# Depthwise convolution, row maximum and 8-bit quantization of a feed-forward layer: work moved between VectorE and ScalarE, fused operations split, a max/min tree replaced by one reduction

### What does this kernel compute?

```python
def act_quant(x):
    scale = 127.0 / clip(max(abs(x), axis=-1), 1e-5)
    return clip(round(x * scale), -128, 127) / scale
h = bit_linear(x, w1)                        # 1024 -> 4096, activations 8-bit, weights in {-1, 0, 1}
h = depthwise_conv1d(h, conv_w, conv_b)      # 3 taps over the sequence, one filter per hidden feature
h = silu(h)
return bit_linear(h, w2)                     # act_quant over the 4096 hidden features, then 4096 -> 1024
```

### What does the change do?

- The centre tap of the convolution with its bias (`vt1`) is done by ScalarE (`Identity` with scale and bias per partition), in place of VectorE. The two other taps and SiLU of chunk `hc - 1` are emitted after the scaling of chunk `hc`.
- In the quantization the conversion to int32 (`iqq`) is done by ScalarE, and VectorE waits for it. The four operations that compare and add in one (`scalar_tensor_tensor`) become a compare (`tensor_scalar`) into a bf16 buffer and an add (`tensor_tensor`), all bf16. The constant -130 goes into the first compare, and the last operation becomes a `tensor_tensor`.
- Both trees become one `reduce_max` of the absolute value, that reads `ubuf` with a stride of one chunk.

```diff
@@ emit_conv_tail (new; called for hc - 1 after the scaling of hc, and once after the loop) @@
+        def emit_conv_tail(i, hc):
+            cpar = hc % 2
+            p.wait("vector", ssm, ss_vt1[(i, hc)])
+            p.op("vector", lambda v, hc=hc, cpar=cpar: v.scalar_tensor_tensor(
+                out=vt2[:, cpar * T1W2:cpar * T1W2 + T1],
+                in0=ubuf[:, hc * T1W2:hc * T1W2 + T1],
+                scalar=cwcol[:, 3 * hc:3 * hc + 1],
+                in1=vt1[:, cpar * T1W2:cpar * T1W2 + T1],
+                op0=ALU.mult, op1=ALU.add))
+            p.op("vector", lambda v, hc=hc, cpar=cpar: v.scalar_tensor_tensor(
+                out=vt1[:, cpar * T1W2:cpar * T1W2 + T1],
+                in0=ubuf[:, hc * T1W2 + 2:hc * T1W2 + 2 + T1],
+                scalar=cwcol[:, 3 * hc + 2:3 * hc + 3],
+                in1=vt2[:, cpar * T1W2:cpar * T1W2 + T1],
+                op0=ALU.mult, op1=ALU.add), inc=vv)
+            ev_conv[(i, hc)] = vv.n
+            p.wait("scalar", vv, ev_conv[(i, hc)])
+            p.op("scalar", lambda sc, hc=hc, cpar=cpar: sc.activation(
+                out=ubuf[:, hc * T1W2 + 1:hc * T1W2 + 1 + T1],
+                in_=vt1[:, cpar * T1W2:cpar * T1W2 + T1], func=AF.Silu),
+                inc=ssm)
+            ss_silu[(i, hc)] = ssm.n
@@ emit_quant_group @@
                 in0=_ap(ubuf, g0 * T1W2 + 1,
                         [[HC * T1W2, 128], [T1W2, ng], [1, T1]]),
-                in1=s28, op=ALU.mult))
-            p.op("vector", lambda v, FD=FD: v.tensor_scalar(
-                out=iqq[:, 0:FD], in0=zscr[:, 0:FD], scalar1=128.0,
-                scalar2=None, op0=ALU.add))
+                in1=s28, op=ALU.mult), inc=vv)
+            ev_z = vv.n
+            p.wait("scalar", vv, ev_z)
...
+            p.op("scalar", lambda sc, FD=FD: sc.activation(
+                out=iqq[:, 0:FD], in_=zscr[:, 0:FD], func=AF.Identity,
+                bias=c128[:, 0:1], scale=1.0), inc=ssm)
+            ev_iqq = ssm.n
+            p.wait("vector", ssm, ev_iqq)
             p.op("vector", lambda v, FD=FD: v.scalar_tensor_tensor(
                 out=dsb[:, 0:FD], in0=zscr[:, 0:FD], scalar=128.0,
                 in1=iqq[:, 0:FD], op0=ALU.add, op1=ALU.subtract))
             p.op("vector", lambda v, FD=FD: v.tensor_scalar(
                 out=accb[:, 0:FD], in0=dsb[:, 0:FD], scalar1=-1.5,
-                scalar2=None, op0=ALU.is_ge))
+                scalar2=-130.0, op0=ALU.is_ge, op1=ALU.add))
             for thr in (-0.5, 0.5, 1.5, 2.5):
-                p.op("vector", lambda v, FD=FD, thr=thr: v.scalar_tensor_tensor(
-                    out=accb[:, 0:FD], in0=dsb[:, 0:FD], scalar=thr,
-                    in1=accb[:, 0:FD], op0=ALU.is_ge, op1=ALU.add))
-            p.op("vector", lambda v, g0=g0, FD=FD: v.scalar_tensor_tensor(
+                p.op("vector", lambda v, FD=FD, thr=thr: v.tensor_scalar(
+                    out=rbuf[:, 0:FD], in0=dsb[:, 0:FD], scalar1=thr,
+                    scalar2=None, op0=ALU.is_ge))
+                p.op("vector", lambda v, FD=FD: v.tensor_tensor(
+                    out=accb[:, 0:FD], in0=accb[:, 0:FD], in1=rbuf[:, 0:FD],
+                    op=ALU.add))
+            p.op("vector", lambda v, g0=g0, FD=FD: v.tensor_tensor(
                 out=hqst[:, g0 * T1:g0 * T1 + FD], in0=accb[:, 0:FD],
-                scalar=-130.0, in1=iqq[:, 0:FD], op0=ALU.add, op1=ALU.add),
-                inc=vv)
+                in1=iqq[:, 0:FD], op=ALU.add), inc=vv)
@@ the loop over chunks, after the scaling of hc @@
-                if hc >= 2:
-                    p.wait("vector", ssm, ss_silu[(i, hc - 2)])
-                p.op("vector", lambda v, hc=hc, cpar=cpar: v.tensor_scalar(
+                p.wait("scalar", vv, ev_u[(i, hc)])
+                p.op("scalar", lambda sc, hc=hc, cpar=cpar: sc.activation(
                     out=vt1[:, cpar * T1W2:cpar * T1W2 + T1],
-                    in0=ubuf[:, hc * T1W2 + 1:hc * T1W2 + 1 + T1],
-                    scalar1=cwcol[:, 3 * hc + 1:3 * hc + 2],
-                    scalar2=cbcol[:, hc:hc + 1], op0=ALU.mult, op1=ALU.add))
...
+                    in_=ubuf[:, hc * T1W2 + 1:hc * T1W2 + 1 + T1],
+                    func=AF.Identity,
+                    scale=cwcol[:, 3 * hc + 1:3 * hc + 2],
+                    bias=cbcol[:, hc:hc + 1]), inc=ssm)
+                ss_vt1[(i, hc)] = ssm.n
+                if hc >= 1:
+                    emit_conv_tail(i, hc - 1)
+            emit_conv_tail(i, HC - 1)
@@ after the last chunk: 14 tensor_tensor, one copy, one tensor_scalar go; in their place @@
+            p.op("vector", lambda v: v.reduce_max(
+                out=maxM[:, 0:T1],
+                in_=_ap(ubuf, 1, [[HC * T1W2, 128], [1, T1], [T1W2, HC]]),
+                axis=AX.X, apply_absolute_value=True), inc=vv)
```

More of the change, by code:

```diff
@@ L129, in build_program @@
     ones_d = nc.inline_tensor(np.ones((128, 1), dtype=np.float32), "c_ones")
+    c128_d = nc.inline_tensor(np.full((128, 1), 128.0, dtype=np.float32),
+                              "c_c128")
     stack = ExitStack()
@@ L140, in build_program @@
     onescol = sb("onescol", (128, 1), F32)
+    c128 = sb("c128", (128, 1), F32)
     gammaBC = sb("gammaBC", (128, D), F32)
@@ L173, in build_program @@
     for dst, srcd in ((ident, ident_d), (identf, identf_d), (esel, esel_d),
-                      (onescol, ones_d)):
+                      (onescol, ones_d), (c128, c128_d)):
         p.op("sync", lambda s, dst=dst, srcd=srcd: s.dma_start(
@@ L683, in build_program @@
          nc.sbuf_tensor("maxM", [128, T1], F32) as maxM, \
-         nc.sbuf_tensor("mtree", [128, (HC // 4) * T1], F32) as mtree, \
+         nc.sbuf_tensor("rbuf", [128, NQG * T1], BF16) as rbuf, \
          nc.sbuf_tensor("f1bc", [128, 4 * T1W2], F32) as f1bc, \
@@ L711, in build_program @@
         ev_conv = {}
+        ss_vt1 = {}
         ss_silu = {}
@@ L743, in emit_quant_group @@
                         [[HC * T1W2, 128], [T1W2, ng], [1, T1]]),
-                in1=s28, op=ALU.mult))
-            p.op("vector", lambda v, FD=FD: v.tensor_scalar(
-                out=iqq[:, 0:FD], in0=zscr[:, 0:FD], scalar1=128.0,
-                scalar2=None, op0=ALU.add))
+                in1=s28, op=ALU.mult), inc=vv)
+            ev_z = vv.n
+            p.wait("scalar", vv, ev_z)
+            if g0 // NQG >= 1:
+                p.wait("scalar", vv, lad[(i, g0 // NQG - 1)])
+            elif i >= 1:
+                p.wait("scalar", vv, lad[(i - 1, (HC - 1) // NQG)])
+            p.op("scalar", lambda sc, FD=FD: sc.activation(
[3 more added lines that the diff above has]
+            p.wait("vector", ssm, ev_iqq)
             p.op("vector", lambda v, FD=FD: v.scalar_tensor_tensor(
```

### What does the profiler show before the change?

The page is one execution under the profiler, slowest core; times in us unless marked ns, Lnnn a source line. Parts: engine busy times, 40 slices in busy tenths (PEclk is TensorE's granted clock), DMA queues, the critical chain, the costliest instruction groups (busy, mean ns, idle before and its releaser), DMA issues. The chain is left out here.

```text
span 5877.4 us, 34458 instructions; the slowest of 8 cores (5834.8 to 5877.4 us)
## 1 busy us (share of the span) xinstructions
PE 1988.7 (34%) x8500; PEld 953.5 (16%) x8500; DVE 3731.4 (63%) x5066; ACT 548.3 (9%) x1210; POOL 25.6 (0%) x52
## 2 busy tenths in 40 slices
PE   0074222073322033332223323233222330165756
PEld 0031011030111021111112111121111110022322
DVE  3223666224666778888888888888888888622222
ACT  2100111000111010000000000000000000000000
POOL 0000000000000000000000000000000000000000
PEclk9977666587666566556556555565555555587878
DMA  5512111312111300000000000000000001423122
GB/s 173 111 15 74 36 43 38 54 15 73 43 38 36 126 15 20 7 13 20 20 20 16 4 20 20 20 16 4 20 20 20 15 0 31 150 73 104 68 102 73
DMA packets 189115, 258.91 MB, mean 44 GB/s; under 512 B 63346, under 2 KB 131186, under 8 KB 186868
## 3 DMA queue, kind: packets, MB, share of 16 engines
q1 hardware_dynamic: 163572, 197.95, 12.0%
q0 software_dynamic: 6912, 16.78, 1.9%
q10 hardware_dynamic: 18432, 41.97, 1.9%
HBM read 188.47 MB, written 75.52 MB: 45 GB/s over the span
## 5 line engine op out<-in xcount | busy, mean ns | idle before, releaser
L808 PE MATMUL ps_a<-xqF,tw 128*128 128x258 bf16 (+1 forms) x2048 | 410.5, 368 | 1441.2 <-DVE ubuf L819 1242.8
L755 DVE SCALAR_TENSOR_TENSOR accb<-dsb,accb 128x2048 bf16<-128x2048 bf16 x256 | 586.9, 2293 | 21.5 <-issue 2.6
L997 PE MATMUL ps_c<-tw,hq 128*128 128x512 bf16 x1024 | 415.4, 406 | 467.7 <-DMA hq<-hqs 388.4
L584 PE MATMUL ps_s<-kf,qf 128*128 128x512 bf16 x1024 | 297.8, 463 | 731.2 <-ACT cols L357 542.0
L808 PEld LDWEIGHTS ps_a<-xqF,tw 128*128 128x128 bf16 x2048 | 239.1, 125 | 1618.5 <-issue 1542.4
L808 PE MATMUL ps_b<-xqF,tw 128*128 128x258 bf16 (+1 forms) x2048 | 412.6, 369 | 182.1 <-DVE ubuf L819 182.1
L852 ACT ACTIVATE ubuf<-vt 128x256 f32<-128x256 f32 x512 | 213.6, 417 | 2591.0 <-DVE vt L844 2591.0
L1004 PE MATMUL ps_d<-tw,hq 128*128 128x512 bf16 x1024 | 414.2, 405 | 0.0
L278 DVE TENSOR_SCALAR htile<-ps_c,f2cols 128x512 f32<-128x512 f32 x32 | 24.0, 750 | 542.4 <-PE ps_d L1004 542.4
L808 PEld LDWEIGHTS ps_b<-xqF,tw 128*128 128x128 bf16 x2048 | 242.4, 126 | 348.8 <-issue 270.2
L844 DVE SCALAR_TENSOR_TENSOR vt<-ubuf,cwcol,vt 128x256 f32<-128x256 f32 x512 | 248.2, 485 | 43.2 <-issue 5.2
(11 more groups left out here) (132 smaller groups left out, 2819.6 us busy)
## 6 DMA issues: line engine op xcount, KB each, us to landing
hqs<-hqst SPq DMA_DIRECT2D x16, 2048.0 KB, 8.7
wstage<-w1T SPq DMA_DIRECT2D x8, 2048.0 KB, 8.4
wstage<-w2T SPq DMA_DIRECT2D x32, 512.0 KB, 3.5
xres<-x_tm SPq DMA_DIRECT2D x32, 512.0 KB, 3.9
x1s<-x1t ACTq DMA_DIRECT2D x32, 512.0 KB, 8.7
qstage<-w1T SPq DMA_DIRECT2D x8, 2048.0 KB, 8.6
qstage<-w2T SPq DMA_DIRECT2D x32, 512.0 KB, 3.4
xres<-x1s SPq DMA_DIRECT2D x32, 512.0 KB, 5.0
```

The costliest lines, as they stand in the source:

```text
L584: t.matmul(ps_s[kb][:, 0:KBW], qf[:, dc * S + qcol: dc * S + qcol + 128], kf[:, dc * S + kb * KBW: dc * S + (kb + 1) * KBW], start=(dc == ...
L755: p.op("vector", lambda v, FD=FD, thr=thr: v.scalar_tensor_tensor(out=accb[:, 0:FD], in0=dsb[:, 0:FD], scalar=thr, in1=accb[:, 0:FD], op0= ...
L808: lo=lo, hi=hi, w0=w0, W=W: t.matmul(bank[:, 0:W], tw[:, dc * H + hc * 128: dc * H + hc * 128 + 128], xqF[:, (par * DC + dc) * WW + (lo - w0):
L997: p.op("tensor", lambda t, qt=qt, hc=hc: t.matmul(ps_c[:, 0:DH], hq2[:, hc * T2 + qt * 128: hc * T2 + qt * 128 + 128], tw[:, hc * D + 0:hc ...
```

### What were the times without the change?

| | |
|---|---|
| time, median of 2 runs | 5882.8 us (5876.87 to 5888.73) |
| profiled execution: time | 5878.94 us |
| profiled execution: span, slowest core | 5877.4 us |
| VectorE busy, whole span | 3731.4 us (63%) |
| TensorE busy, whole span | 1988.7 us (34%) |
| ScalarE busy, whole span | 548.3 us (9%) |
| 2500 to 4850 us, VectorE busy | 1998.70 us of 2350.00 |
| 2500 to 4850 us, TensorE busy | 705.30 us, granted clock 0.58 |
| 2500 to 4850 us, ScalarE busy | 172.75 us |
| eight matmuls of one chunk, near 3590 us | 1.04 to 1.88 us |
| one scaling to the next (a tile with a memset), near 3598 us | 2.45 us |

### What was expected?

VectorE was taken to set the pace where the change acts, so work leaving its queue saves time unless it then waits. 5883 - 225 - 190 - 20 = about 5448 us; predicted 5445 us, range 5340 to 5600.

### Did it help?

The edit saved 6.0% of the run time.

The changed kernel takes 5520.68 us (median of 11 runs, 5510.08 to 5569.12), the kernel before 5891.69 us (10 runs, 5870.28 to 5914.85): ratio 0.9398, 95% interval 0.9366 to 0.943, some 371 us less.

What follows compares the result with a forecast made beforehand.

Steps and rivals of the forecast that it cites:

- The convolution, 250 us less and 25 given back to TensorE: Convolution: 512 chunks each lose one VectorE operation and a gap, 250 us less; TensorE partly limits, so 25 us given back.
- The 25 us: Convolution: TensorE's eight matmuls, up to 1.88 us against VectorE's 1.8 us per chunk, become the limit in part; 25 us back.
- The maximum, 190 us less if the stride costs nothing: Maximum trees: per tile about 20.5 us become one reduction of about 8.7 us; 11.8 x 16 = 190 us less.
- Quantization, 20 us less: Quantization: split saves 1.4 us per group, moved conversion 1.227; waiting costs 2.1, gaps 0.24; net 0.3 x 64, 20 us less.
- The strongest way to be slower: Convolution on ScalarE: Identity/SiLU switches each load a table, 1.283 us; about 6500 us; slower by over 2% had chance 0.04.

### Why was the prediction right, and which terms were off?

The prediction was 5445 us with a range of 5340 to 5600; 5520.68 us was measured. It said that VectorE sets the pace where the change acts, so that what leaves its queue leaves the time, unless VectorE then waits. That mechanism held. That the total fell into the range is partly luck: the three terms promised 225 us (convolution), 190 us (maximum) and 20 us (quantization), 435 in all, and the parts gave 260, 80 and 12, so that one term too small hid a third of another's miss. By themselves the parts sum to 352 us less; the 371 us of the whole lie above that by no more than the spread of the runs.

**Main cause of the outcome.** The kernel became 371 us faster, and 260 us of that come from one move: the convolution's centre tap went to ScalarE, and VectorE asks for its result one chunk later. With this part alone the kernel took 5612.26 us against 5872.51. VectorE's pass through a chunk went from 2.29 to 1.79 us, and there are 512 of them. The deferral is what makes it pay: with the same operations on the same engines, but the tap asked for in its own chunk, VectorE waited 0.81 us in a chunk and the kernel took 5937.45 us, slower than before (fifteen of the 16 tiles took 2710.8 us, against 2655.9 before and 2416.1 with the deferral).

**The convolution, 250 us less and 25 given back to TensorE.** The 250 us were about right (260 measured for the part, 256 by the starts of its tiles). The 25 us were not lost. The argument was that TensorE's eight matmuls take up to 1.88 us at the low clock while VectorE's pass would take only 1.8. But 1.88 us is the slow case: TensorE was busy for 1.38 us per chunk on average (364.9 us for `ps_a` and 340.8 for `ps_b`, over 512 chunks), and with two banks it works ahead. With the convolution's part alone VectorE's gap in front of a scaling was 0.170 us (54.4 us over 320 scalings); before it was 0.166, by these two rows from 2400 to 4800 us (70.2 us over 424). That is 2 us in all.

```profile
L819 DVE TENSOR_TENSOR ubuf<-ps_a,f1bc 128x258 f32<-128x258 f32 (+1 forms) x212 | 90.5, 427 | 34.9 <-issue 28.5 <-PE ps_b L808 6.3
L819 DVE TENSOR_TENSOR ubuf<-ps_b,f1bc 128x258 f32<-128x258 f32 (+1 forms) x212 | 90.4, 426 | 35.3 <-issue 28.0 <-PE ps_a L808 7.3
```

**The maximum, 190 us less if the stride costs nothing: the step that was mis-sized.** The two trees took 20.5 us per tile; the forecast counted 8 small operations in them where there are 6 besides the three short ones, but its 20.5 us are those of the trace. The single reduction was put at 8.7 us per tile, at the rate of a contiguous reduction; it took 15.468 us, so putting it in the trees' place gave 80 us (5792.87 us against 5872.51 with that part alone). The stride does cost: a reduction of as many elements, 8192, took 8.686 us when they were adjacent or 8 bytes apart, 14.577 us when 16 bytes apart and 15.468 us at the real 1032 bytes, there with and without the absolute value. The missing 6.8 us x 16 tiles = 109 us is more than the whole miss of the forecast (76 us); the unneeded 25 us, 10 us more from the convolution and the 19 us by which the whole gained more than its parts stand on the other side. The kernel before was also 9 us slower over ten runs than the 5883 us that the forecast started from. The trees had not paid this: in them an operation over 2048 columns took 2.293 us, 1.12 ns per element, near the 1.06 ns of the reduction over adjacent elements (8.686 us over 8192) and far from its 1.89 ns at the real stride. Their innermost step goes over adjacent elements, which is the likely reason.

**Quantization, 20 us less: right, as a difference of two larger terms.** Splitting the fused compare and add gave 75 us by itself: the pair takes 0.694 + 1.225 us where the fused one takes 2.293. The add of two bf16 tensors was estimated at 1.25 us from how much a one-input operation gained with 16-bit data; the kernel before has no such add, so this was an analogy, and it held. Had the add stayed at 2.293 us, the split would have cost time. The table in the Trainium skill, "VectorE: DVE Perf Modes", section "The perf-mode tier table", gives 1224 ns for this add and 693 ns for the one-input operation; the traces agree (1225 and 694). Moving the conversion to ScalarE took 63 us back by itself: 2.00 us of ScalarE and 0.26 us of handoffs stand where VectorE needed 1.31 us, and VectorE, which takes its instructions in program order, stood idle for these 2.26 us. So 75 - 63 = 12 us, against 20 forecast; the wait had been put at 2.1 us.

**The strongest way to be slower, a table load at every switch between ScalarE's two functions, Identity for the tap and SiLU.** It did not happen: in the profile after, ScalarE loaded one table at the first tap, and none in the 2400 us of the stage behind it.

```profile
L869 ACT ACT_TABLE_LOAD x1 | 1.3, 1283 | 129.0 <-DVE ubuf L856 129.0
```

The Trainium skill, "ScalarE: Activation LUTs", section "Table sets: the hidden batching unit", states that cheap functions such as identity are in every set; this row agrees.

What stays open: why a stride of 16 bytes and one of 1032 bytes differ by 6% (the rows of elements also started at other distances, 64 and 4 bytes), and whether a layout of `ubuf` with adjacent chunks would be worth its cost elsewhere. Neither was tried.

### What carries over to other kernels?

Work moved off the limiting engine saves time if that engine doesn't have to wait for the result longer than the work took it. Here the convolution's tap gave 260 us when its result was asked for one step later and cost 65 us when it was asked for at once; the conversion to int32, asked for at once, cost 63 us. Before costing a reduction, look at the distance between the elements that it reads one after another: in float32, 16 bytes or more took 1.7 to 1.8 times as long as adjacent ones. A fused operation isn't always the shorter one: on 16-bit data the two operations that it stands for took 1.92 us against 2.29.

### What did the runs show of the hardware that was not expected?

- A strided float32 reduction of 8192 elements on VectorE: 8.686 us up to a distance of 8 bytes, 14.577 us at 16 bytes, 15.468 us at 1032 bytes.
- ScalarE's tap with a scale and a bias per partition took 0.601 us on 256 columns, SiLU on as many columns without them 0.417 us. The Trainium skill, "ScalarE: Activation LUTs", section "What ACT_TABLE_LOAD costs", gives about 93 ns for each such operand; the difference of 0.184 us agrees.
- TensorE's granted clock was higher, not lower, where more matmuls ran per microsecond: 0.64 from 2500 to 4400 us after the change (1.68 matmuls per us) and with the convolution's part alone (1.61), 0.59 from 2500 to 4700 us before (1.46), 0.56 with the tap on ScalarE but asked for at once (1.42). The median duration of one matmul into `ps_a` in the stage went from 417 to 275 ns, which is the move from mostly the lower level (1.2 GHz) to mostly the upper one (2.4 GHz). No run here isolates the reason. VectorE's waits for TensorE in this stage were short either way, so there was little for the higher clock to win.
